# Two-layer graph attention on one core: deeper weight ring, last tiles group by group, groups finished in halves, general path in the same block

## The chip, the cores and the metric

One core of one Trainium2 chip runs the kernel. The metric is the device time of one execution in microseconds (us). The kernel before took 468.76 us, the median of three runs (467.96 to 470.11).

## What is computed

Two attention layers over a graph of 4096 nodes with 128 features, each followed by a residual and a layer norm. `adj` is 4096 x 4096 int32, about 1% of it ones.

```python
# layer 0
H = x @ W_fc + b_fc
scores = (H @ w_att[:d])[:, None] + (H @ w_att[d:])[None, :] + b_att
alpha = softmax(where(adj > 0, scores, -1e9), axis=1)
x = layernorm(x + alpha @ H)
# layer 1
h = x @ W
e = (h @ a[:D])[:, None] + (h @ a[D:])[None, :]
e = where(e > 0, e, 0.01 * e)
attention = softmax(where(adj > 0, e, -1e12), axis=1)
out = layernorm(x + elu(attention @ h))
```

## The kernel before, in words

**Two paths.** `fast_path` is what runs. It also sums up whether any logit is too large, and writes that as `flag`. Behind it stand two further blocks, `general_layer` (L1036) called twice by `general_path`: in each, every engine loads `flag` and jumps over its code where it is 0, which it is for these inputs. A block ends with a barrier of all engines.

**The first 210 us** read `adj`, turn it into bytes (`store`, 32 tiles of 4096 bytes a partition), and compute layer 0.

**Layer 1.** Destination nodes lie in 8 groups of 512 columns, source nodes in 32 tiles of 128. For tile `j` ACT computes relu(fac * grow - 1) for many columns (`excess`, L417), DVE adds 1 and multiplies by the mask byte (`mask_in`, L685), and PE adds features(tile) x weights to one PSUM bank per group. The *first share* covers groups 0 to 4, the *second share* groups 5 to 7: 32 tiles of 128 x 1536 weights, three matmuls each, and each fp32 matmul shows as two rows of the trace (L935). A weight tile sits in one of `DEEP = 3` slots (`late_ring`); ACT may fill tile j's slot once PE has used tile j-3. Its feature tile is made on POOL by `late_features(j)`: a 128 x 127 TENSOR_SCALAR (L315) and a one-column COPY (L317), under the same rule of three.

**Groups 0 to 4 are finished inside the second share**, in an order written out by hand on each engine. With q = j // 2, for group g:
- PE: `project(g)` (L954, four fp32 matmuls) behind tile 4g+1.
- DVE: `invert(g)` (L707, L708) behind mask 4g+3; `elu(g)` (L712) behind mask 4g+5; `statistics(g)` (L723, L726) between masks 4g+6 and 4g+7; `norm(g)` (L731, then four TENSOR_SCALAR at L735) behind mask 4g+8.
- ACT: `elu_parts(g)` (four exps L445, four relus L448) behind excess 4g+4.
- POOL: `residual(g)` (L308, y + x, 128 x 512) behind features 4g+6; `root(g)` (L301, L303: variance + eps, then to the power -0.5) behind features 4g+7.
- SP: one store of the group (L253).

The flag is finished there too: behind tile 26 PE sums it (L1026), and DVE copies it (L812) behind mask 29 after a wait for PE.

**Groups 5 to 7** follow when all 32 tiles are done: sums leave PSUM (L409, L679), then three projections, then inverts, elus, residuals, statistics, roots and norms of the three groups, much of it for several groups in a row, then three stores.

Of the kernel before, what the change touches and what calls it, by code (L numbers as in the profile page):

```python
# [47 lines left out]
DEEP = 3  # L48
# [26 lines left out]
def fast_path(nc, ident, flag, x_rows, adj_rows, out_rows, w_fc, b_fc, w_att, b_att, w_gat, a_gat):  # L75
    with ExitStack() as ctx:
# [14 lines left out]
        banks = ctx.enter_context(nc.psum_tensor("banks", [P, 8, BANK], F32))  # L91
        store = sb("store", [P, TILES, N], U8)
# [40 lines left out]
        feats = at("feats", [P, 2 + DEEP, D], F32, adj_at + 12 * KB)  # L133

        ring = ((ring_00, ring_01), (ring_10, ring_11))
        late_ring = (ring_20, ring_00, ring_10)
# [29 lines left out]
        def rows_of(first):  # L166
# [29 lines left out]
            "chain", "var_ready", "var_step", "rstd_ready", "shift_ready", "out_act", "out_dve", "out_done"))  # L196

# [36 lines left out]

        block = ctx.enter_context(nc.Block())

        @block.sync
        def _(sp):
# [10 lines left out]
            for g in range(GROUPS):  # L249
                sp.wait_ge(out_dve, g + 1)  # L250
                if g >= NB:
                    sp.wait_ge(out_act, g - NB + 1)
                sp.dma_start(out_rows[:, 2 * g:2 * g + 2, :],  # L253
                             y[:, rows(g), :].rearrange("p (q b) f -> p q (b f)", b=2)).then_inc(out_done, 16)
            sp.wait_ge(out_done, 16 * GROUPS)

        @block.gpsimd
        def _(pool):
# [52 lines left out]
            def late_features(j):  # L311
                u = 2 + j % DEEP
                if j >= DEEP:
                    pool.wait_ge(used, NC * (TILES - 1) + j - DEEP + 1)
                nc.gpsimd.tensor_scalar(feats[:, u, 0:D - 1], x_sb[:, j, 0:D - 1], low[:, j:j + 1], nlow[:, j:j + 1],  # L315
                                        ALU.mult, ALU.add)
                nc.gpsimd.tensor_copy(feats[:, u, D - 1:D], low[:, j:j + 1]).then_inc(late_feats_ready, 1)  # L317
# [18 lines left out]
            for g in range(NB + 1, GROUPS - 1):  # L336
                residual(g)
            for g in range(NB, GROUPS):
                root(g)

        @block.scalar
        def _(act):
# [63 lines left out]
            def sums_off(share):  # L406
                for g in range(NB * share, GROUPS if share else NB, 2):
                    act.wait_ge(acc_done, g + 1)
                    nc.scalar.copy(sums_of(g), acc_of(g)).then_inc(sums_act, 1)  # L409
# [21 lines left out]
            def second_share(j):  # L431
                if j == 0:
                    act.wait_ge(grown, GROUPS)
                elif j < DEEP:
                    act.wait_ge(*((used, NC * (TILES - 2) + 1) if j == 1 else (acc_done, 3)))
                else:
                    act.wait_ge(used, NC * (TILES - 1) + j - DEEP + 1)
                excess(j, late_ring[j % DEEP][:, :], grow_b[:, :])
# [79 lines left out]
            sums_off(1)  # L518
            for g in range(NB, GROUPS):
                elu_parts(g)  # L520
            for g in range(NB, GROUPS):
                act.wait_ge(shift_ready, g + 1)
                for t in range(GROUP * g, GROUP * g + GROUP // 2):
                    last = nc.scalar.activation(y[:, t, :], y[:, t, :], ACT.Identity, bias=shift[:, t:t + 1],
                                                scale=rstd[:, t:t + 1])
                last.then_inc(out_act, 1)

        @block.vector
        def _(dve):
# [146 lines left out]
            def sums_off(share):  # L676
                for g in range(NB * share + 1, GROUPS if share else NB, 2):
# [3 lines left out]
            def mask_in(q, u, to, first, end, count):  # L681
                dve.wait_ge(excess_ready, count)
                r = to[:, :].rearrange("p (t l) -> p t l", l=P)
# [4 lines left out]
            def mask_part(q, u, c):  # L688
                mask_in(q, u, ring[u][c], *PARTS[c], NC * (2 * q + u) + c + 1)
# [6 lines left out]
            def second_share(q, u):  # L696
                j = 2 * q + u
                mask_in(q, u, late_ring[j % DEEP], NB, GROUPS, NC * TILES + j + 1)
# [16 lines left out]
            def add_residual(g):  # L715
                dve.wait_ge(elu_ready, g + 1)
                chained(nc.vector.tensor_tensor(y[:, rows(g), :], y[:, rows(g), :], x_sb[:, rows(g), :], ALU.add))

            def statistics(g):
                if g not in (NB, GROUPS - 1):  # L720
                    dve.wait_ge(y_ready, g + (g < NB))
# [7 lines left out]
            def norm(g):  # L729
# [4 lines left out]
                for t in range(GROUP * g + (0 if g < NB else GROUP // 2), GROUP * (g + 1)):  # L734
                    last = nc.vector.tensor_scalar(y[:, t, :], y[:, t, :], rstd[:, t:t + 1], shift[:, t:t + 1],  # L735
                                                   ALU.mult, ALU.add)
                last.then_inc(out_dve, 1)

# [78 lines left out]
            sums_off(1)  # L817
            for g in range(NB, GROUPS):
                invert(g)
            elu(NB)  # L820
            add_residual(NB)
            statistics(NB)
            for g in range(NB + 1, GROUPS):
                elu(g)
            add_residual(GROUPS - 1)
            for g in range(NB + 1, GROUPS):
                statistics(g)
            for g in range(NB, GROUPS):
                norm(g)

        @block.tensor
        def _(pe):
# [93 lines left out]

            def second_share(j):
# [4 lines left out]
                last = j == TILES - 1  # L932
                for g in range(NB, GROUPS):
                    at_ = (g - NB) * BANK
                    ins = nc.tensor.matmul(acc_of(g), feats[:, 2 + j % DEEP, :], late_ring[j % DEEP][:, at_:at_ + BANK],  # L935
                                           start=j == 0, stop=last)
                    if last:
                        ins.then_inc(acc_done, 1)
                if not last:
                    ins.then_inc(used, 1)  # L940

            def project(g):
# [3 lines left out]
                if g == NB:  # L946
                    pe.wait_ge(sums_act, 5)
                    pe.wait_ge(sums_dve, 3)
                if slot(g) == 2:
                    pe.wait_ge(flag_ready, 1)  # L950
                elif g >= 2:
# [70 lines left out]
            for q in range(PAIRS):  # L1022
                second_share(2 * q)
                if q == FLAG_PAIR:
# [3 lines left out]
                second_share(2 * q + 1)  # L1028
                if q % 2 == 0 and q // 2 < NB:
                    project(q // 2)  # L1030
            for g in range(NB, GROUPS):
                project(g)


def general_layer(nc, ident, flag, x, x_sb, h_sb, adj, out, w, bias, att_row, b_att, masked, leaky):
# [4 lines left out]

    tag = f"general{int(leaky)}_"
    with ExitStack() as ctx:
        sb = lambda name, shape, dt: ctx.enter_context(nc.sbuf_tensor(name, shape, dt))
        sem = lambda name: ctx.enter_context(nc.semaphore(name))
        w_sb, bias_sb, b_att_sb = sb(tag + "w", [P, D], F32), sb(tag + "bias", [P, D], F32), sb(tag + "b_att", [P, 1], F32)
        att_sb = sb(tag + "att", [P, 2, D], F32)
        d_row = sb(tag + "d_row", [P, N], F32)
        logit, mask, adj_t = sb(tag + "logit", [P, N], F32), sb(tag + "mask", [P, N], F32), sb(tag + "adj", [P, N], I32)
        xt, xT, ht = sb(tag + "xt", [P, D], F32), sb(tag + "xT", [P, P], F32), sb(tag + "ht", [P, D], F32)
        prod, sd = sb(tag + "prod", [P, 2, D], F32), sb(tag + "sd", [P, 2], F32)  # L1050
        s_all = sb(tag + "s", [P, TILES], F32)
        neg_max, total, linv = sb(tag + "neg_max", [P, 1], F32), sb(tag + "total", [P, 1], F32), sb(tag + "linv", [P, 1], F32)
        weightsT = sb(tag + "wT", [P, 2, GROUP * P], F32)
        y, z = sb(tag + "y", [P, D], F32), sb(tag + "z", [P, D], F32)
# [211 lines left out]
```

## Time and profile before

| what | value |
|---|---|
| median of 3 runs | 468.76 us |
| profiled execution, its time | 469.58 us |
| its span in the trace | 467.6 us |
| second share, first to last matmul | 352.2 to 444.5 us |
| last store issued, landed | 460.4 us, about 462.2 us |
| PE busy over the span | 417.3 us (89%) |
| DVE, ACT, POOL busy | 342.8, 337.6, 105.7 us |

Times in the views are from the span's start. The profiled execution took 2.0 us more than its span, and 0.8 us more than the median of the runs. A row of a timeline merges neighbouring instructions of a line; the bracket at its end is the engine's idle time before it and who ended it.

### The profile page before, as it was taken

What the parts mean: (1) busy time and instruction counts of PE and PEld (TensorE: products, weight loads), DVE (VectorE), ACT (ScalarE), POOL (GpSimd) and SP (SyncE); (2) the same over time, 40 slices, a digit from 0 to 9 for tenths busy, and PEclk for the clock granted to TensorE, in tenths of its full rate; (3) what the DMA queues carried; (4) which work ended last, traced back from release to release, by engine and by line L of the source; (5) the groups of instructions that cost most, each with busy time, mean ns of one, the idle gap of its engine ahead of it and who ended that gap; (6) DMA issues with size and microseconds to landing.
All of it is one profiled execution on the core that took longest, in us unless ns stands there. A gap on an engine that the chain in (4) does not pass through costs nothing.

```text
span 467.6 us, 5770 instructions
## 1 busy us (share of the span) xinstructions
PE 417.3 (89%) x1804; PEld 257.7 (55%) x1804; DVE 342.8 (73%) x621; ACT 337.6 (72%) x410; POOL 105.7 (23%) x146
## 2 busy tenths in 40 slices
PE   3949999999999998969999999999999999989920
PEld 2847877878787786835444444444444444434420
DVE  1598878989898896727677666766785888887563
ACT  2447788888888988588679787787787666675352
POOL 1350002112020211010330000000003866669222
PEclk9987999999999999989999999999999999999975
DMA  8959999999997979500000000000000000000002
GB/s 289 409 175 337 406 409 407 408 410 407 407 409 276 381 286 347 189 0 1 0 0 1 0 0 0 0 0 0 0 1 0 0 23 24 22 22 24 0 1 69
DMA packets 23043, 71.78 MB, mean 154 GB/s; under 512 B 2277, under 2 KB 6632, under 8 KB 23016
## 3 DMA queue, kind: packets, MB, share of 16 engines
q1 hardware_dynamic: 22864, 71.38, 40.1%
q8 instruction: 14, 0.23, 0.2%
q14 instruction: 13, 0.11, 0.1%
q10 hardware_dynamic: 152, 0.07, 0.1%
HBM read 69.34 MB, written 2.10 MB: 153 GB/s over the span
## 4 chain that ended last, share of the span: by engine, by line
PE 65%; DVE 13%; ACT 10%; POOL 6%; issue 3%; DMA 2%; ACTq 0%; DVEq 0%; POOLq 0%
PE banks L915 26%; PE banks L873 23%; PE banks L935 7%; PE banks L860 5%; DVE ring L685 5%; POOL y L308 3%; DVE mask L542 2%; ACT ring L417 2%; ACT y L445 2%; ACT ring L380 2%; ACT ring L448 2%; DMA adj_sb<-in_adj 1%; DVE stats L723 1%; PE banks L847 1%; PE banks L888 1%
## 5 line engine op out<-in xcount | busy, mean ns | idle before, releaser
L685 DVE SCALAR_TENSOR_TENSOR ring<-ring,store 128x1536 f32<-128x1536 f32 x96 | 150.6, 1578 | 60.1 <-ACT ring L417 59.3
L915 PE MATMUL banks<-ring,feats 128*128 128x512 f32 x320 | 139.9, 598 | 5.4 <-ACT feats L414 4.2
L873 PE MATMUL banks<-ring,feat 128*128 128x512 f32 x512 | 128.6, 404 | 4.7 <-ACT ring L380 4.7
L873 PEld LDWEIGHTS banks<-ring,feat 128*128 128x128 f32 x512 | 96.1, 193 | 25.6 <-issue 5.2
L915 PEld LDWEIGHTS banks<-ring,feats 128*128 128x128 f32 x320 | 61.0, 192 | 81.7 <-issue 71.7
L417 ACT ACTIVATE ring<-grow_a,minus,fac 128x1536 f32<-128x1536 f32 x64 | 92.5, 1452 | 18.4 <-PE banks L915 18.3
L935 PE MATMUL banks<-ring,feats 128*128 128x512 f32 x192 | 85.8, 596 | 2.8 <-DVE ring L685 2.3
L373 ACT COPY store<-banks 128x2048 uint16<-128x2048 uint16 x32 | 59.7, 1864 | 20.9 <-PE banks L860 20.9
L380 ACT CAST ring<-store 128x1024 fp32r<-128x1024 uint8 x64 | 64.5, 1049 | 3.7 <-PE banks L873 2.9
L417 ACT ACTIVATE ring<-grow_b,minus,fac 128x1536 f32<-128x1536 f32 x32 | 52.9, 1680 | 18.7 <-PE banks L935 18.7
L935 PEld LDWEIGHTS banks<-ring,feats 128*128 128x128 f32 x192 | 35.3, 190 | 48.8 <-issue 46.2
L610 DVE CAST ring<-store 128x1024 fp32r<-128x1024 uint8 x64 | 44.1, 690 | 20.1 <-ACT store L373 11.5
L315 POOL TENSOR_SCALAR feats<-x_sb,low,nlow 128x127 f32<-128x127 f32 x32 | 29.1, 911 | 130.0 <-PE banks L935 120.8
L542 DVE TENSOR_SCALAR mask<-store 128x1024 uint8<-128x1024 int32 x72 | 47.4, 701 | 0.0
L860 PE MATMUL banks<-ident,mask 128*128 128x128 bf16 x512 | 37.7, 224 | 9.2 <-DVE mask L542 9.2
L280 POOL TENSOR_TENSOR var<-mv,eps 128x4 f32<-128x4 f32 x8 | 5.1, 634 | 167.5 <-DVE mv L642 167.5
L542 DVE TENSOR_SCALAR mask<-adj_sb 128x1024 uint8<-128x1024 int32 x56 | 39.9, 745 | 2.8 <-DMA adj_sb<-in_adj 2.6
L860 PEld LDWEIGHTS banks<-ident,mask 128*128 128x128 bf16 x512 | 30.2, 99 | 17.8 <-DVE mask L542 8.9
L308 POOL TENSOR_TENSOR y<-y,x_sb 128x512 f32<-128x512 f32 x6 | 13.3, 2224 | 24.8 <-DVE y L712 24.8
L412 ACT ACTIVATE feats<-x_sb,nlow,low 128x127 f32 (+1 forms) x32 | 15.7, 491 | 2.2 <-PE banks L915 0.5
L445 ACT ACTIVATE y<-banks,linv 128x128 f32<-128x128 f32 x32 | 9.3, 391 | 8.9 <-DVE linv L708 8.9
L275 POOL TENSOR_TENSOR feat<-store,feat 128x512 fp32r<-128x512 f32 x8 | 10.5, 1324 | 21.9 <-ACT feat L368 21.9
(118 smaller groups left out, 269.9 us busy)
## 6 DMA issues: line engine op xcount, KB each, us to landing
store<-in_adj SPq DMA_DIRECT2D x72, 512.0 KB, 7.2
adj_sb<-in_adj SPq DMA_DIRECT2D x56, 512.0 KB, 6.8
x_sb<-in_x SPq DMA_DIRECT2D x4, 512.0 KB, 5.6
out_x<-y SPq DMA_DIRECT2D x8, 256.0 KB, 2.2
store<-in_L_gnn_W_fc SPq DMA_DIRECT2D x1, 64.0 KB, 2.0
store<-in_L_gnn_W ACTq DMA_DIRECT2D x1, 64.0 KB, 3.8
store<-in_L_gnn_w_att ACTq DMA_DIRECT2D x1, 1.0 KB
store<-in_L_gnn_a ACTq DMA_DIRECT2D x1, 1.0 KB
```

The costliest lines, as they stand in the source:

```text
L308: nc.gpsimd.tensor_tensor(y[:, rows(g), :], y[:, rows(g), :], x_sb[:, rows(g), :], ALU.add).then_inc(y_ready, 1)
L315: nc.gpsimd.tensor_scalar(feats[:, u, 0:D - 1], x_sb[:, j, 0:D - 1], low[:, j:j + 1], nlow[:, j:j + 1], ALU.mult, ALU.add)
L373: nc.scalar.copy(store[:, rows(g), c * QW:(c + 1) * QW].bitcast(U16), turned[:, k % 2].rearrange("p t q l -> p t (q l)").bitcast(U16)).the ...
L380: nc.scalar.copy(ring_slot(n), masks(k, n)).then_inc(grown_act, 1)
L417: nc.scalar.activation(to, source, ACT.Relu, bias=minus1[:, :], scale=fac[:, bass.ds(j, 1)]).then_inc(excess_ready, 1)
L542: nc.vector.tensor_scalar(mask8[:, i % 6, :], landing(i), 0.0, float(MASK_BYTE), ALU.is_gt, ALU.mult).then_inc(converted, 1)
L610: nc.vector.tensor_copy(ring_slot(n), masks(k, n)).then_inc(grown_dve, 1)
L685: nc.vector.scalar_tensor_tensor(out=r, in0=r, scalar=1.0, in1=m, op0=ALU.add, op1=ALU.mult).then_inc(weights_ready, 1)
L860: last = nc.tensor.transpose(turned[:, k % 2, t, m, :], rows_[:, m * P:(m + 1) * P], ident16[:, :])
L873: last = nc.tensor.matmul(acc[:, g % 2, :], feat[:, 2 * q + b, part, :], ring1[:, n, b * GROUP * P:(b + 1) * GROUP * P], start=(q == 0 and ...
L915: ins = nc.tensor.matmul(acc_of(g), feats[:, u, :], ring[u][c][:, at_:at_ + BANK], start=isinstance(j, int) and j == 0, stop=last)
L935: ins = nc.tensor.matmul(acc_of(g), feats[:, 2 + j % DEEP, :], late_ring[j % DEEP][:, at_:at_ + BANK], start=j == 0, stop=last)
```

## The change

Six edits, all in layer 1 and behind it.

1. **Slots.** Tiles 0 and 1 keep two of the old slots; tiles from 2 on use 12 new ones in `store`, in the bytes of groups 0 to 4, which are free once the last first-share mask is done (new waits on `weights_ready`). Features get as many. `excess(j)` and `late_features(j)` of j >= 14 wait for PE's tile j-12.
2. **Norms of groups 0 to 4** are split: DVE does two tiles, ACT two (`norm` on ACT, behind excess 4g+11).
3. **x + 1** for groups 5 to 7 is made on POOL (`plus_one`, a 128 x 512 TENSOR_SCALAR), behind `late_features(2q+1)`, and `root(4)` for the first, at q = 11, 12, 13.
4. **Last five tiles.** Tiles 0 to 26 go as before. Tiles 27 to 31 are done for group 5, then 6, then 7, with `project(5)` and `project(6)` behind tile 28 of the next group.
5. **Groups 5 to 7 in halves**, one group after the other: y = max(sum/l + x + 1, min(exp, 1) + x), two tiles at a time.
6. **General path in the same block**: each engine loads the flag at the end of its own program and jumps over both layers.

```diff
-DEEP = 3
+DEEP = 12
+LATE = 5
...
@@ SP
-            for g in range(GROUPS):
+            for g in range(NB):
                 sp.wait_ge(out_dve, g + 1)
-                if g >= NB:
-                    sp.wait_ge(out_act, g - NB + 1)
+                sp.wait_ge(out_act, g + 1)
                 sp.dma_start(...)
-            sp.wait_ge(out_done, 16 * GROUPS)
+            for g in range(NB, GROUPS):
+                for h in range(2):
+                    sp.wait_ge(late_normed, 2 * (g - NB) + h + 1)
+                    if g == GROUPS - 1 and h == 1:
+                        sp.wait_ge(last_normed, 1)
+                    sp.dma_start(...)
+            sp.wait_ge(flag_ready, 1)
+            redo = sp.value_load(flag[0:1, 0:1])
+            sp.wait_ge(out_done, 16 * (GROUPS + GROUPS - NB))
+            with sp.If(redo != 0):
+                for layer in general:
+                    layer.sync(sp)
...
@@ POOL
             def late_features(j):
-                u = 2 + j % DEEP
-                if j >= DEEP:
+                if j == 2:
+                    pool.wait_ge(weights_ready, NC * TILES)
+                if j >= DEEP + 2:
                     pool.wait_ge(used, NC * (TILES - 1) + j - DEEP + 1)
...
                 late_features(2 * q + 1)
                 if g < NB:
                     root(g)
-            for g in range(NB + 1, GROUPS - 1):
-                residual(g)
+                if q in (11, 12, 13):
+                    plus_one(q - 11 + NB)
             for g in range(NB, GROUPS):
-                root(g)
+                for h in range(2):
+                    late_roots(g, h)
...
@@ ACT
                 second_share(2 * q + 1)
                 if q == 0:
                     sums_off(0)
-            sums_off(1)
-            for g in range(NB, GROUPS):
-                elu_parts(g)
...
+                if q % 2 == 1 and 1 < q // 2 < NB + 2:
+                    norm(q // 2 - 2)
+            sums_off(NB)
+            late_exps(NB)
+            late_exps(NB + 1)
+            late_norm(NB, 0)
+            late_norm(NB, 1)
+            sums_off(GROUPS - 1)
+            late_norm(NB + 1, 0)
+            late_exps(GROUPS - 1)
+            late_norm(NB + 1, 1)
+            late_norm(GROUPS - 1, 0)
+            late_norm(GROUPS - 1, 1)
...
@@ DVE
+            def linear(g, h):
+                if h == 0:
+                    dve.wait_ge(late_exp, 2 * (g - NB) + 1)
+                dve.wait_ge(x1_plus, g - NB + 1)
+                dve.wait_ge(linv_ready, g + 1)
+                for n in (2 * h, 2 * h + 1):
+                    t = GROUP * g + n
+                    last = nc.vector.scalar_tensor_tensor(out=y[:, t, :], in0=slots(g)[:, n, 0:D], scalar=linv[:, t:t + 1],
+                                                          in1=y[:, t, :], op0=ALU.mult, op1=ALU.add)
+                last.then_inc(late_linear, 1)
...
+            def finish(g):
+                for h in range(2):
+                    curved(g, h)
+                    late_statistics(g, h)
+                for h in range(2):
+                    late_shifts(g, h)
...
-            sums_off(1)
-            for g in range(NB, GROUPS):
+            invert(NB)
+            linear(NB, 1)
+            linear(NB, 0)
+            sums_off(NB + 1)
+            finish(NB)
+            for g in range(NB + 1, GROUPS):
                 invert(g)
...
+                linear(g, 1)
+                linear(g, 0)
+                finish(g)
+            last_tile = TILES - 1
+            dve.wait_ge(late_shift, 2 * NB2)
+            nc.vector.tensor_scalar(y[:, last_tile, :], ...).then_inc(last_normed, 1)
...
@@ PE
-            for q in range(PAIRS):
-                second_share(2 * q)
-                if q == FLAG_PAIR:
+            for j in range(TILES - LATE):
+                second_share(j)
+                if j == 2 * FLAG_PAIR:
                     pe.wait_ge(bad_ready, 1)
...
             for g in range(NB, GROUPS):
-                project(g)
+                for j in range(TILES - LATE, TILES):
+                    if g == NB:
+                        pe.wait_ge(late_feats_ready, j + 1)
+                        pe.wait_ge(weights_ready, NC * TILES + j + 1)
+                    late_weighted(j, g)
+                    if g > NB and j == TILES - LATE + 1:
+                        project(g - 1)
+            project(GROUPS - 1)
```

`curved(g, h)` is a SCALAR_TENSOR_TENSOR and a TENSOR_TENSOR of 128 x 256, `late_statistics` two BATCH_NORM_STATS and two aggregates, `late_shifts` one short instruction behind a wait for POOL's `late_roots(g, h)` (the two instructions of `root` on two columns). `late_exps(g)` on ACT is four exps, the third behind `linear(g, 1)`; `late_norm(g, h)` normalizes two tiles.

## Rows read from the trace of the kernel before

**Rows 1.** The page's part 4: the chain that ended last, by engine.
```profile
PE 65%; DVE 13%; ACT 10%; POOL 6%; issue 3%; DMA 2%; ACTq 0%; DVEq 0%; POOLq 0%
```

**Rows 2.** Groups by line and shape, 352 to 468 us (count | busy us, mean ns | idle).
```profile
L935 PE MATMUL banks<-ring,feats 128*128 128x512 f32 x192 | 85.8, 596 | 2.8 <-DVE ring L685 2.3 <-POOL feats L317 0.3
L685 DVE SCALAR_TENSOR_TENSOR ring<-ring,store 128x1536 f32<-128x1536 f32 x30 | 52.4, 1754 | 12.7 <-ACT ring L417 12.6
```

**Rows 3.** The chain of waits in time order, one cycle (start us, us, what).
```profile
377.81 2.72 POOL y L308
380.55 0.89 DVE stats L723 x4
381.45 0.38 DVE mv L726 x4
381.83 1.64 DVE ring L685
383.80 1.14 ACT y L445 x4
384.94 1.03 ACT ring L448 x4
385.97 1.56 ACT ring L417
387.56 1.76 DVE ring L685
389.32 0.61 DVE y L712
390.00 2.72 POOL y L308
```

**Rows 4.** The timeline, first cycle (start us, us, engine, line, instruction, idle before).
```profile
363.56 1.67 ACT L417 ACTIVATE ring<-grow_b,minus,fac 128x1536 f32<-128x1536 f32 x1 [0.77 <-PE banks L935]
...
367.06 1.26 POOL L308 TENSOR_TENSOR y<-y,x_sb 128x512 f32<-128x512 f32 x1
```

**Rows 5.** The timeline of DVE and POOL, about tiles 12 and 24 to 26.
```profile
383.68 1.74 DVE L685 SCALAR_TENSOR_TENSOR ring<-ring,store 128x1536 f32<-128x1536 f32 x1
...
384.64 1.11 POOL L315 TENSOR_SCALAR feats<-x_sb,low,nlow 128x127 f32<-128x127 f32 x1
...
420.19 2.41 POOL L303 TENSOR_TENSOR rstd<-var,minus_half 128x4 f32<-128x4 f32 x1
...
422.61 0.46 POOL L315 TENSOR_SCALAR feats<-x_sb,low,nlow 128x127 f32<-128x127 f32 x1
...
423.86 3.43 DVE L685 SCALAR_TENSOR_TENSOR ring<-ring,store 128x1536 f32<-128x1536 f32 x2
...
423.98 3.56 POOL L315 TENSOR_SCALAR feats<-x_sb,low,nlow 128x127 f32<-128x127 f32 x1
```

**Rows 6.** The timeline of PE, tiles 24 to 26 and 27 to 31.
```profile
423.28 7.99 PE L935 MATMUL banks<-ring,feats 128*128 128x512 f32 x18 [0.26 <-POOL feats L317]
...
431.32 13.14 PE L935 MATMUL banks<-ring,feats 128*128 128x512 f32 x30
```

**Rows 7.** PE behind an idle stretch, and a window table (clock in the column PEclk, 0.50).
```profile
205.80 4.28 PE L915 MATMUL banks<-ring,feats 128*128 128x512 f32 x6 [4.22 <-ACT feats L414]
...
205.80:208.70 2.90, 2.90 (x4) 1.34 (x5) 0.87 (x3) 2.90 (x5) 0.00 (x0) 0.50 0.00 0
```

**Rows 8.** The timeline of the tail: projections, and a root's second instruction.
```profile
445.14 2.95 PE L954 MATMUL banks<-w_out,grow_b 128*128 128x129 f32 x24 [0.68 <-ACT grow_b L409]
...
457.81 1.02 POOL L303 TENSOR_TENSOR rstd<-var,minus_half 128x4 f32<-128x4 f32 x1
```

**Rows 9.** SP's last stores, and SP's waits (who waited: us in total, times, longest).
```profile
458.43 1.96 SPq L253 DMA_DIRECT2D out_x<-y  x3
...
SPq L1042 <- PEq L1042: 3.7, 2, 3.0
SPq L76 <- DMA out_x<-y: 1.8, 1, 1.8
```

More of the change, by code:

```diff
@@ L406, in sums_off @@
             def sums_off(share):
-                for g in range(NB * share, GROUPS if share else NB, 2):
+                for g in (0, 2, 4) if share == 0 else (share,):
                     act.wait_ge(acc_done, g + 1)
@@ L517, in _ @@
                     sums_off(0)
-            sums_off(1)
-            for g in range(NB, GROUPS):
-                elu_parts(g)
-            for g in range(NB, GROUPS):
[L522 to L526, printed above, removed]
+                if q % 2 == 1 and 1 < q // 2 < NB + 2:
[11 more added lines that the diff above has]
+            late_norm(GROUPS - 1, 1)
+            act.wait_ge(flag_ready, 1)
+            with act.If(act.value_load(flag[0:1, 0:1]) != 0):
+                for layer in general:
+                    layer.scalar(act)
         @block.vector
@@ L676, in sums_off @@
             def sums_off(share):
-                for g in range(NB * share + 1, GROUPS if share else NB, 2):
+                for g in (1, 3) if share == 0 else (share,):
                     dve.wait_ge(acc_done, g + 1)
@@ L816, in _ @@
                     invert(g)
-            sums_off(1)
-            for g in range(NB, GROUPS):
-                invert(g)
[L820 to L829, printed above, removed]
+            invert(NB)
[4 more added lines that the diff above has]
+            for g in range(NB + 1, GROUPS):
+                invert(g)
+                linear(g, 1)
[3 more added lines that the diff above has]
+            dve.wait_ge(late_shift, 2 * NB2)
+            nc.vector.tensor_scalar(y[:, last_tile, :], y[:, last_tile, :], rstd[:, last_tile:TILES],
+                                    shift[:, last_tile:TILES], ALU.mult, ALU.add).then_inc(last_normed, 1)
+            dve.wait_ge(flag_ready, 1)
+            with dve.If(dve.value_load(flag[0:1, 0:1]) != 0):
+                for layer in general:
+                    layer.vector(dve)
         @block.tensor
@@ L931, in second_share @@
                     pe.wait_ge(grown, GROUPS)
-                last = j == TILES - 1
                 for g in range(NB, GROUPS):
[L934 to L940, printed above, removed]
+                    last = late_weighted(j, g)
+                last.then_inc(used, 1)
             def project(g):
@@ L1027, in _ @@
                                      ).then_inc(bad_summed, 1)
-                second_share(2 * q + 1)
-                if q % 2 == 0 and q // 2 < NB:
-                    project(q // 2)
+                if j % 4 == 1 and j // 4 < NB:
+                    project(j // 4)
             for g in range(NB, GROUPS):
-                project(g)
[L1035 to L1043, printed above, removed]
-        sem = lambda name: ctx.enter_context(nc.semaphore(name))
[L1045 to L1054, printed above, removed]
-        mean, var, std = sb(tag + "mean", [P, 1], F32), sb(tag + "var", [P, 1], F32), sb(tag + "std", [P, 1], F32)
-        eps = sb(tag + "eps", [P, 1], F32)
-        ps = ctx.enter_context(nc.psum_tensor(tag + "ps", [P, 6, BANK], F32))
@@ new lines, in _ @@
+                for j in range(TILES - LATE, TILES):
[6 more added lines that the diff above has]
+            project(GROUPS - 1)
+            pe.wait_ge(flag_ready, 1)
+            with pe.If(pe.value_load(flag[0:1, 0:1]) != 0):
+                for layer in general:
+                    layer.tensor(pe)
@@ L1225, in general_path @@
[L1225 to L1234 removed]
+            dve.wait_ge(landed, 16 * LOADS)
```

441 lines of the change are left out of this document (271 added, 170 removed).

## The prediction

> **What bounds the kernel now.** I read the chain of waits first: 65% of the span is PE [rows 1]. The second share is nearly so: its 192 matmul rows start every 0.43 us when nothing is late (18 in 7.99 us and 30 in 13.14 us [rows 6], less the last row's overlap), so 32 tiles take 82.5 us, five projections 4.5, together 87; from 352.2 to 444.5 us it took 92.3. Only about 5 us of waiting can be won there. The mean of 596 ns [rows 2] counts overlap and misleads.
>
> The chain in time order says where those 5 us come from [rows 3]. One cycle, four tiles, runs from POOL's residual at 377.81 to the next at 390.00: 12.2 us, where PE needs 4 x 2.58 + 0.9 = 11.2. It goes residual 2.7, statistics 1.3, mask 1.6, invert, exps and relus 2.2, excess 1.6, mask 1.8, elu 0.6, residual. No step waits for a slot or for PE; they stand in program order on DVE, ACT and POOL. After the five groups come eight PE-bound tiles, then 15.5 us of finishing to the last store at 460.0, landing, and barriers to 467.6.
>
> **Slots, groups 0 to 4.** More slots don't touch that cycle: excess(4g+5) still stands behind `elu_parts(g)`, statistics still between two masks. Norm's split takes two of four DVE operations from where DVE waits for ACT anyway, and ACT has the time (four excesses 6.5, exps and relus 2.2, norm about 0.9: 9.6 of 12.2 us): nothing. Only the first cycle waited for slots (ACT 0.77 us for PE [rows 4]; the residual there also started late behind a POOL feature). I take 0.6 us earlier, bounds 0 and 1.3. So mask 24 ends at 421.1 instead of 421.7, and `root(4)`, which ended at 420.19 + 2.41 = 422.60 [rows 5], ends at 422.0.
>
> **x + 1, and features 24.** Here I expect the loss. Before, features(24) began right at `root(4)`'s end (422.61, 0.46 us [rows 5]) and PE started tile 24 at 423.28 [rows 6]. Now `plus_one(5)` stands in between: 512 columns on POOL, price from the residual of that size without company, 1.26 us [rows 4], plus 0.2 for DVE's two norms, so to 423.4. What follows depends on how DVE's masks treat POOL. Features of 0.46 us took 1.11 when a mask had begun before (383.68 to 385.42; they ended at 385.75, 0.33 behind it), and 3.56 when two masks stood back to back (423.86 to 427.29; ended at 427.54, 0.25 behind the second) [rows 5]. POOL stands still while a mask runs, and at the seam of two masks it gets only 0.33 - 0.25 = 0.08 us.
>
> Before, three slots spaced the masks and left gaps. Now ACT has all excesses to tile 29 done by about 426, the slots are free (tile 29 needs PE's tile 17), so DVE runs masks 25 to 29 without a gap, at 1.67 us each from 423.4 to 431.8. Then it stops by itself: the flag's copy behind mask 29 waits for PE's tile 26. Features(24) needs 0.33 us without a mask; four seams give 0.32, so it and its copy end with the fifth mask. So PE, done with tile 23 at 422.1, gets tile 24 at about 431.9: **8.6 us late** against 423.28. The bounds: 0.9 (POOL unhindered: plus_one, then features, 424.2) and 9.2 (no progress at all at seams). I take 8.6, by the nearest row, the 3.56. Behind it POOL runs alone: features 25 and 26, with the second x + 1 (0.6, 1.3, 0.6 us), come well before PE asks.
>
> The Trainium skill's page "SBUF — State Buffer", section "Who interferes with whom", speaks against this: the shared port pair goes to whichever instruction issues first, for the whole of it, so a waiting POOL instruction would get it at the next seam. The row doesn't agree: the features issued at 423.98, before the mask that began at 425.5, and still finished behind it. By the page's rule the sum would be that of rival 1.
>
> **Clock.** PE now idles 9.8 us. After an idle stretch of 4.22 us PE's six rows took 4.28 us, at a granted clock of 0.50, the lower level [rows 7], where six at 0.43 are 2.6: **1.7 us**, bounds 0 and 2.5. So tile 26 and the flag's sum, at 431.3 before, end at 441.6.
>
> **The last five tiles and the finish**, counted from that moment, S. Before: S to the last store's issue 431.3 to 460.0, 28.7 us. After:
> - DVE gets the flag at S+0.2, does masks 30 and 31 (1.75, 1.67); tile 31 of group 5 waits for that, and group 5 is complete at S+4.8 instead of 4.3.
> - Groups 6 and 7 take 4.3 + 0.9 each (project inside), so matmuls end at S+15.1. DVE, not PE, sets the end, as follows.
> - project(5) is done at S+7.4. Per group DVE then does in order: invert 0.4 (in rows 3 mask end to exps 0.33); `linear(g,1)`, then two exps on ACT (0.65, from four in 1.14 [rows 3]), `linear(g,0)`: 1.2 (estimate, 0.25 to 0.3 for each of 128 columns, as the statistics' four in 0.89); two halves of curved and statistics at 1.6 each (two steps of 0.46, from elu's 0.61 for 512 columns; two statistics 0.5; two aggregates 0.2): 3.2; then the root of the second half, variance 0.2 and power 1.02 [rows 8] with links 1.5, and shifts 0.2. That is 6.5 us, and the next `invert` stands behind the shifts. POOL's root, 1.5 us, is exposed three times.
> - Group 5 also waits for group 6's sums before its halves (1.5 us). So S + 7.4 + 0.2 + 3 x 6.5 + 1.5 + 0.6 for the last norm and links = **S+29.2**. ACT's copy of group 7's sums stands behind group 5's norms, and project(7) (a third of 2.95 [rows 8], some more at the low clock) ends about S+21, before invert(7) at S+22: nothing.
>
> So the new tail is 0.5 us longer: it starts 7.5 us earlier than before but takes 8 longer, since three groups follow one another where before their steps ran abreast. Bounds: -1.5 (the power on two columns at half price) and +2.
>
> **The end.** The last stores were issued by 460.4 and landed 1.8 later, at 462.2 [rows 9]; the other 5.4 us to the span's end are three barriers and two rounds of loading the flag and jumping, of which SP waited 3.7 for PE [rows 9], once for 3.0. Now the loads and PE's jump lie ahead of the end, and one barrier of about 0.4 us remains: **-5.0**. Bounds: -5.2, and -2.3 if SP's jump costs what PE's long one did, which no row shows for SP. The six half-size stores cost nothing; five go under DVE's work.
>
> **Sum.** 8.6 + 1.7 + 0.5 - 5.0 = +5.8 (the first cycle's 0.6 is already in the 8.6). The profiled execution's 469.58 becomes 475.4; it stood 0.8 above the median, so 474.6. With the terms' bounds the case runs from 471.5 to 477.
>
> **Rivals.** About 0.5%, 2.3 us, is what a measurement of this kernel can tell from no change.
> 1. *POOL gets in at each seam.* Features(24) pass at 425.1, their copy a mask later, features(25) at 430.8, x + 1 and features(26) when DVE stops at the flag; S is 437 to 438 with a slow PE start, and +0.5 - 5.0 makes +1.2 to +2.2: 470.5. For it: the power began at 420.19 [rows 5], so the short instruction ahead of it had got through between masks 23 and 24. Against: the 3.56.
> 2. *Not slower: POOL never starves.* If masks 25 to 29 leave gaps, as before (0.46 for features 27), because DVE waits for ACT, features(24) come at 424.2, S is 432.0, and 0.7 + 0.5 - 5.0 = -3.8: 465.0. It decides where features(24) end: below about 428 the time is no longer above before's, below 425 it is clearly under. For it: more DVE gaps than I count, any of over 0.4 us lets features through. Against: slots and excesses are there in time.
> 3. *The general path still costs.* SP's jump over both layers takes the 3 us that PE's took: +2.7 on any case; on mine 477.
> 4. *The change doesn't do what it says for the slots*: that is part of my forecast, as the 12.2 us cycle stays.
>
> **How the numbers follow.** My case 0.50 (with rival 3 on it 0.05 more), rival 1 0.18, rival 2 0.27. Slower by over 0.5% (above 471.1) holds my case and a little of rival 1: 0.56; within it most of rival 1 and the slow edge of rival 2: 0.17; faster 0.27. The range goes from rival 2's middle to the upper bound of my case, 464.5 to 477; my case alone 471.5 to 477.
>
> **What would show it.** In the profile after: a PE gap of 8 to 10 us ahead of tile 24, ended by POOL's features; one L315 row of 6 to 8 us beside five masks back to back; a low clock behind it; 12.2 us cycles in groups 0 to 4 as before; the flag copied at about 441; the last store about 29 us behind that; 2.5 us from its issue to the span's end. I am wrong if PE never waits for POOL at tile 24, or if cycles fall to 11.2, or if the tail from the flag is under 25 us.

## The result and the profile after

The change makes the kernel **slower**: 473.08 us, median of 6 runs (472.8 to 475.52), against 468.36 for the kernel before on the same chip. The ratio is 1.0105, 95% interval 1.0072 to 1.0138. The prediction was 474.6.

The profiled executions took 469.58 and 473.02 us. The second share began anywhere from 348.5 to 353.4 us in the eleven profiles used here, though the kernels differ little ahead of it. So all kernels below are compared by stage (us, read from the timelines of one profile each), by that profile's own marks: the start of the second share, tile 24's first matmul, PE's sum of the flag, the issue of the last store, and the span's end.

| profile | share to tile 24 | tile 24 to flag | flag to last store | last store to end |
|---|---|---|---|---|
| before | 71.1 | 7.9 | 28.8 | 7.5 |
| after | 80.0 | 9.4 | 27.8 | 2.1 |

The stages add up to +8.9 + 1.5 - 1.0 - 5.4 = +4.0, and the second share began 0.6 earlier in its span: the 3.4 us between the two profiled times.

**The loss** stands where [rows 5, 6] showed features(24) at 422.61 and tile 24 at 423.28. Before, masks 27 and 28 each began behind a wait for ACT, and the features made about them took 0.46 us (at 427.65 and 429.74). DVE's timeline before:

```profile
427.86 1.86 DVE L685 SCALAR_TENSOR_TENSOR ring<-ring,store 128x1536 f32<-128x1536 f32 x1 [0.57 <-ACT ring L417]
430.43 1.76 DVE L685 SCALAR_TENSOR_TENSOR ring<-ring,store 128x1536 f32<-128x1536 f32 x1 [0.72 <-ACT ring L417]
```

POOL's timeline after:

```profile
419.05 2.41 POOL L333 TENSOR_TENSOR rstd<-var,minus_half 128x4 f32<-128x4 f32 x1
421.45 1.51 POOL L361 TENSOR_SCALAR y<-x_sb 128x512 f32<-128x512 f32 x1
422.95 8.45 POOL L347 TENSOR_SCALAR deep_feats<-x_sb,low,nlow 128x127 f32<-128x127 f32 x1
431.35 0.18 POOL L349 COPY deep_feats<-low 128x1 f32<-128x1 f32 x1
431.52 0.46 POOL L347 TENSOR_SCALAR deep_feats<-x_sb,low,nlow 128x127 f32<-128x127 f32 x1
...
455.40 0.69 POOL L357 TENSOR_TENSOR rstd<-var,minus_half 128x2 f32<-128x2 f32 x1
```

DVE's timeline of the same kernel:

```profile
421.49 0.59 DVE L812 SCALAR_TENSOR_TENSOR shift<-mv,rstd 128x4 f32<-128x4 f32 x1 [0.91 <-POOL rstd L333]
422.12 0.92 DVE L816 TENSOR_SCALAR y<-y,rstd,shift 128x128 f32<-128x128 f32 x2
422.63 8.43 DVE L771 SCALAR_TENSOR_TENSOR deep_ring<-deep_ring,store 128x1536 f32<-128x1536 f32 x5
...
441.25 0.15 DVE L935 CAST flag<-banks 1x1 int32<-1x1 f32 x1 [10.19 <-PE banks L1162]
...
456.13 0.16 DVE L852 SCALAR_TENSOR_TENSOR shift<-mv,rstd 128x2 f32<-128x2 f32 x1 [1.03 <-POOL rstd L357]
```

And PE's, from the start of the second share:

```profile
351.58 5.31 PE L1057 MATMUL banks<-ring,feats 128*128 128x512 f32 x12
...
431.59 9.50 PE L1057 MATMUL banks<-deep_ring,deep_feats 128*128 128x512 f32 x18 [9.72 <-POOL deep_feats L349]
441.02 0.19 PE L1162 MATMUL banks<-one,bad 128*1 128x1 f32 x2
...
447.53 1.05 PE L1090 MATMUL banks<-w_out,grow_b 128*128 128x129 f32 x8
```

An operation that takes 0.46 us takes 8.45, beside five masks that follow each other without a gap (8.43 us for five). It ends at 431.40, 0.34 behind the fifth. PE waits 9.72 us for it, and DVE then waits 10.19 for PE, since the flag's copy stands behind mask 29. The next features take 0.46 again: the masks have stopped.

The chain of waits holds the same features, and shows the cycle of groups 0 to 4 unchanged: 376.63 to 388.84 is 12.2 us, as in [rows 3].

```profile
376.63 2.72 POOL y L338
...
388.84 2.73 POOL y L338
...
422.96 8.44 POOL deep_feats L347
```

The busy time by stretch gives the granted clock (the number ahead of the DMA share) once PE starts again, 0.62 and then 1.00:

```profile
431.59:435.60 4.01, 4.01 (x6) 1.89 (x7) 0.00 (x0) 0.00 (x0) 4.01 (x8) 0.62 0.02 4
435.60:441.20 5.60, 5.60 (x16) 2.23 (x14) 0.00 (x0) 0.00 (x0) 2.93 (x9) 1.00 0.00 0
```

**The gain** is the end. The last store is issued at 468.82 and the span ends 2.1 us later, at 470.95. SP's waits no longer hold the 3.7 us for PE of [rows 9]; one of 0.5 is left:

```profile
SPq L1411 <- PEq L1411: 0.5, 1, 0.5
```

### The profile page after: what moved, and what is told of

The parts are those of the page before. It is cut to its first block, busy times and chain, and to the rows that moved or that the text cites. A ratio compares the mean times of both kernels' runs of the same rounds, so it can differ in the third digit from the quotient of the medians.

```text
span 470.9 us, 5774 instructions
## 1 busy us (share of the span) xinstructions
PE 419.6 (89%) x1804; PEld 258.9 (55%) x1804; DVE 343.5 (73%) x628; ACT 338.6 (72%) x413; POOL 111.5 (24%) x154
## 4 chain that ended last, share of the span: by engine, by line
PE 61%; DVE 15%; ACT 9%; POOL 8%; issue 3%; DMA 3%; ACTq 0%; POOLq 0%; DVEq 0%
PE banks L1044 26%; PE banks L1002 22%; PE banks L1057 5%; PE banks L989 4%; DVE deep_ring L771 3%; POOL y L338 3%; DVE mask L628 3%; DMA adj_sb<-in_adj 2%; POOL deep_feats L347 2%; ACT deep_ring L467 2%; DVE ring L771 2%; ACT ring L430 2%; PE banks L976 1%; ACT y L522 1%; ACT ring L525 1%
## 5 line engine op out<-in xcount | busy, mean ns | idle before, releaser
L1044 PE MATMUL banks<-ring,feats 128*128 128x512 f32 x320 | 141.1, 602 | 5.4 <-ACT feats L464 4.2
L771 DVE SCALAR_TENSOR_TENSOR ring<-ring,store 128x1536 f32<-128x1536 f32 x66 | 98.3, 1501 | 48.6 <-ACT ring L467 47.8
L1044 PEld LDWEIGHTS banks<-ring,feats 128*128 128x128 f32 x320 | 61.2, 193 | 82.0 <-issue 72.0
L1057 PE MATMUL banks<-deep_ring,deep_feats 128*128 128x512 f32 x180 | 82.1, 605 | 12.2 <-POOL deep_feats L349 9.7
L1057 PEld LDWEIGHTS banks<-deep_ring,deep_feats 128*128 128x128 f32 x180 | 33.5, 194 | 54.9 <-issue 42.8
L771 DVE SCALAR_TENSOR_TENSOR deep_ring<-deep_ring,store 128x1536 f32<-128x1536 f32 x30 | 51.8, 1746 | 10.2 <-ACT deep_ring L467 10.2
L696 DVE CAST ring<-store 128x1024 fp32r<-128x1024 uint8 x64 | 44.0, 689 | 18.2 <-ACT store L423 11.8
L347 POOL TENSOR_SCALAR deep_feats<-x_sb,low,nlow 128x127 f32<-128x127 f32 x30 | 26.4, 882 | 103.8 <-DVE ring L771 103.8
L467 ACT ACTIVATE deep_ring<-grow_b,minus,fac 128x1536 f32<-128x1536 f32 x30 | 48.2, 1690 | 0.0
L522 ACT ACTIVATE y<-banks,linv 128x128 f32<-128x128 f32 x20 | 5.7, 368 | 14.2 <-DVE linv L794 14.2
```

Source lines behind the costliest of these rows:

```text
L347: nc.gpsimd.tensor_scalar(to[:, 0:D - 1], x_sb[:, j, 0:D - 1], low[:, j:j + 1], nlow[:, j:j + 1], ALU.mult, ALU.add)
L467: nc.scalar.activation(to, source, ACT.Relu, bias=minus1[:, :], scale=fac[:, bass.ds(j, 1)]).then_inc(excess_ready, 1)
L696: nc.vector.tensor_copy(ring_slot(n), masks(k, n)).then_inc(grown_dve, 1)
L771: nc.vector.scalar_tensor_tensor(out=r, in0=r, scalar=1.0, in1=m, op0=ALU.add, op1=ALU.mult).then_inc(weights_ready, 1)
L1044: ins = nc.tensor.matmul(acc_of(g), feats[:, u, :], ring[u][c][:, at_:at_ + BANK], start=isinstance(j, int) and j == 0, stop=last)
L1057: ins = nc.tensor.matmul(acc_of(g), late_feats(j), late_ring(j)[:, (g - NB) * BANK:(g - NB + 1) * BANK], start=j == 0, stop=j == TILES - 1)
```

## The experiments

All change the kernel after, but for the slots alone, which change the kernel before. Each ratio is to the kernel before on the same chip. Stage times are in us, from one profile of each kernel, in the columns of the table above.

| kernel | median | ratio to before, interval | to tile 24 | to flag | to store | to end |
|---|---|---|---|---|---|---|
| x + 1 early | 467.08 | 0.9967, 0.9933 to 1.0001 | 70.6 | 16.1 | 27.8 | 2.1 |
| lead of three | 471.40 | 1.0059, 1.0035 to 1.0083 | 75.0 | 10.3 | 29.9 | 2.1 |
| features ahead | 463.30 | 0.9871, 0.9845 to 0.9896 | 70.1 | 8.1 | 29.5 | 2.1 |
| own blocks | 477.75 | 1.0189, 1.0162 to 1.0216 | 80.0 | 9.7 | 27.8 | 7.3 |
| roots covered | 462.37 | 0.9855, 0.9825 to 0.9885 | 70.1 | 8.1 | 27.2 | 2.1 |
| last tiles in order | 467.67 | 0.9988, 0.9962 to 1.0013 | 70.1 | 8.1 | 33.4 | 2.2 |
| slots alone | 471.34 | 1.0045, 1.0027 to 1.0063 | 70.5 | 11.8 | 28.9 | 7.1 |
| both together | 462.55 | 0.9868, 0.9838 to 0.9898 | 72.6 | 7.8 | 26.4 | 2.2 |
| x + 1 in the gaps | 461.73 | 0.9827, 0.9796 to 0.9857 | 71.4 | 7.8 | 26.3 | 2.2 |

**1. x + 1 early.** Is it `plus_one(5)` that makes features(24) late, or the masks?

```diff
-                if q in (11, 12, 13):
-                    plus_one(q - 11 + NB)
+                if q == 2:
+                    for late in range(NB, GROUPS):
+                        plus_one(late)
```

> The changed kernel with the three x + 1 instructions moved on POOL to behind features 5, where POOL lies idle (352 to 364 us); nothing else. Theory (masks back to back lock POOL out, and x + 1 only puts features(24) on the wrong side of that run): features 24 and 25 now get through ahead of mask 25, and features(26) is caught instead until mask 29 ends, near 431. PE waits about 4 us at tile 26 and not 9.7 at tile 24; the flag's copy moves from 441.2 to about 435; the time falls by about 6, to 467 us. Rival (x + 1 alone is the cause, without it POOL keeps up): no PE wait for POOL, flag near 430, 461 to 462 us. Rival (the finish on DVE sets the end anyway): no change, 473.

Measured 467.08. Features(24) got through, and features(25) was caught instead: PE waits 6.19 us at tile 25, where about 4 at tile 26 were expected. POOL's timeline (features 24 and 25), then DVE's, then PE's (tile 24, then 25 and 26):

```profile
418.40 0.46 POOL L347 TENSOR_SCALAR deep_feats<-x_sb,low,nlow 128x127 f32<-128x127 f32 x1
...
419.00 8.91 POOL L347 TENSOR_SCALAR deep_feats<-x_sb,low,nlow 128x127 f32<-128x127 f32 x1
```

```profile
419.14 8.43 DVE L772 SCALAR_TENSOR_TENSOR deep_ring<-deep_ring,store 128x1536 f32<-128x1536 f32 x5
```

```profile
419.07 2.84 PE L1058 MATMUL banks<-deep_ring,deep_feats 128*128 128x512 f32 x6 [0.26 <-POOL deep_feats L349]
428.10 7.10 PE L1058 MATMUL banks<-deep_ring,deep_feats 128*128 128x512 f32 x12 [6.19 <-POOL deep_feats L349]
```

So x + 1's place decides which features are caught, not whether any are. One tile more in hand when it happens is worth 2.8 us up to the flag (86.6 from the share's start, not 89.4). The medians differ by 6.0. In the two profiles the other 3 us lie ahead of the second share (it begins at 348.53, not 351.58), where nothing was moved, so the hit on 467 is partly luck.

**2. Lead of three.** Same order on POOL, but masks 25 to 29 spaced as by the old three slots.

```diff
+                elif j in (24, 25, 26, 27):
+                    act.wait_ge(used, NC * (TILES - 1) + j - 3 + 1)
```

> The changed kernel, but ACT's excess of tiles 24 to 27 waits for PE's tile three before it, as with the three slots of before; x + 1 stays where the change put it. Theory (it is the slots' lead that lets masks run back to back): DVE has to stop behind mask 26, near 426, features(24) end there and not at 431.4, PE starts tile 24 near 426.6 after 4.8 us of waiting, flag near 436, time about 468. Rival (the place of x + 1 in POOL's order alone is the cause): features(24) end at 431.4 as before and the time stays at 473.

Features(24) now meets two masks and takes 3.44, ending 0.34 behind the second (423.55 + 3.42 = 426.97). Tile 24 starts 5.0 us earlier in the share than after:

```profile
423.87 3.44 POOL L347 TENSOR_SCALAR deep_feats<-x_sb,low,nlow 128x127 f32<-128x127 f32 x1
```

```profile
427.50 10.34 PE L1059 MATMUL banks<-deep_ring,deep_feats 128*128 128x512 f32 x18 [4.71 <-POOL deep_feats L349]
```

```profile
423.55 3.42 DVE L773 SCALAR_TENSOR_TENSOR deep_ring<-deep_ring,store 128x1536 f32<-128x1536 f32 x2
434.43 1.76 DVE L773 SCALAR_TENSOR_TENSOR deep_ring<-deep_ring,store 128x1536 f32<-128x1536 f32 x1 [7.46 <-ACT deep_ring L467]
```

With two masks in a row instead of five, PE waits 4.71 us instead of 9.72. The total missed, 471.4 where 468 was expected. Behind the wait PE's eighteen rows took 10.34 us instead of 9.50. The spaced masks also come late behind the flag (DVE waits 7.46 for ACT), PE waits three times for them, and the stage to the last store takes 2.1 us more.

**3. Features ahead.** Masks and slots as after, but POOL makes features eight tiles ahead (`AHEAD = 8`), so none is due while the masks run.

```diff
-                late_features(2 * q)
+                if q == 0:
+                    for j in range(AHEAD):
+                        late_features(j)
+                if 2 * q + AHEAD < TILES:
+                    late_features(2 * q + AHEAD)
...
-                late_features(2 * q + 1)
+                if 2 * q + AHEAD < TILES:
+                    late_features(2 * q + AHEAD + 1)
```

> The changed kernel with POOL making features eight tiles ahead of their place in its order (features 2q+8 and 2q+9 where 2q and 2q+1 stood), so that all are made before x + 1 and before the long run of masks; masks, x + 1 and everything else stay. Theory: PE no longer waits for POOL, tile 24 starts near 421.7, the flag comes at about 431, when mask 29 is done, masks 30 and 31 hold PE for about 1 us, group 5 is complete near 435.8 instead of 446, the time falls by about 10 to 463, below the kernel before. Rival (the finish on DVE sets the end anyway): falls by less than 3.

Measured 463.3, as expected: 9.8 us under the kernel after. The five masks run as in the kernel after (8.43), and POOL is starved as there, only now it is the second x + 1 that stands still, for 9.47 us, and nobody waits for it yet. PE's timeline, then POOL's (the three x + 1 together, then the second alone) and DVE's:

```profile
420.70 10.86 PE L1063 MATMUL banks<-deep_ring,deep_feats 128*128 128x512 f32 x24 [0.98 <-DVE deep_ring L777]
431.49 0.19 PE L1168 MATMUL banks<-one,bad 128*1 128x1 f32 x2
431.61 2.84 PE L1063 MATMUL banks<-deep_ring,deep_feats 128*128 128x512 f32 x6
434.93 1.10 PE L1063 MATMUL banks<-deep_ring,deep_feats 128*128 128x512 f32 x2 [0.48 <-DVE deep_ring L777]
437.01 2.81 PE L1063 MATMUL banks<-deep_ring,deep_feats 128*128 128x512 f32 x6 [0.99 <-DVE deep_ring L777]
```

```profile
423.09 13.04 POOL L362 TENSOR_SCALAR y<-x_sb 128x512 f32<-128x512 f32 x3
...
424.58 9.47 POOL L362 TENSOR_SCALAR y<-x_sb 128x512 f32<-128x512 f32 x1
```

```profile
424.27 8.43 DVE L777 SCALAR_TENSOR_TENSOR deep_ring<-deep_ring,store 128x1536 f32<-128x1536 f32 x5
...
432.69 4.18 DVE L777 SCALAR_TENSOR_TENSOR deep_ring<-deep_ring,store 128x1536 f32<-128x1536 f32 x2
```

The way to the flag is 11.2 us shorter than after; 1.7 us are given back behind it: masks 30 and 31 start 0.9 later behind PE's sum, since mask 29 now ends after it, and take 4.18 instead of 3.40 beside an x + 1; PE waits 0.48 and 0.99 for them.

**4. Own blocks.** The general layers go back behind the block, as before (same `If` per engine, in a block for each layer).

```diff
-            with sp.If(redo != 0):
-                for layer in general:
-                    layer.sync(sp)
...
+        first_block.close()
+        for layer in general:
+            with nc.Block() as block:
+                @block.sync
+                def _(sp):
+                    with sp.If(sp.value_load(flag[0:1, 0:1]) != 0):
+                        layer.sync(sp)
...
```

> The changed kernel with the general path's two layers in blocks of their own behind the first, each engine loading the flag at the head of each block, as before the change. Theory: everything to the last store is as in the changed kernel, and two flag rounds, PE's long jump among them, and two barriers come back: 5.0 us more, 478. Rival (the flag loads and jumps cost as much inside the block, or the new code's place costs time earlier): less than 2 us more.

Measured 477.75; the last store to the span's end takes 7.3 us instead of 2.1, so moving the path is worth 5.2. SP's waits hold PE's jump again, 3.2 us of it at once:

```profile
SPq L1162 <- PEq L1162: 4.0, 2, 3.2
```

**5. Roots covered.** On top of run 3: the shifts of a group wait for POOL's root only behind the next group's invert and linear, so its 1.03 us wait is covered; ACT's two steps move accordingly.

```diff
@@ ACT
+            sums_off(GROUPS - 1)
             late_norm(NB, 0)
             late_norm(NB, 1)
-            sums_off(GROUPS - 1)
-            late_norm(NB + 1, 0)
             late_exps(GROUPS - 1)
+            late_norm(NB + 1, 0)
...
@@ DVE
-                for h in range(2):
-                    late_shifts(g, h)
...
                 linear(g, 1)
                 linear(g, 0)
+                for h in range(2):
+                    late_shifts(g - 1, h)
                 finish(g)
+            for h in range(2):
+                late_shifts(GROUPS - 1, h)
```

> The kernel with features eight tiles ahead, and in the finish DVE's shifts of groups 5 and 6 moved behind the next group's invert and linear (ACT copies group 7's sums ahead of group 5's norms, and does group 7's exps ahead of group 6's norms). Theory (in the finish DVE's order sets the end, and POOL's root is exposed once a group): two of the three waits of DVE for POOL's root, 1.0 us each and the links, go; the last store comes about 2.3 us sooner after the flag, 461.0 us. Rival (PE's project(7), which ended about 454, or ACT's copies set the end): less than 1 us.

Flag to store went from 29.5 to 27.2, the expected 2.3. Of the three waits of 1.03 one is left, in DVE's timeline:

```profile
458.21 0.16 DVE L858 SCALAR_TENSOR_TENSOR shift<-mv,rstd 128x2 f32<-128x2 f32 x1 [1.03 <-POOL rstd L358]
```

The profiled executions, 465.13 and 463.12, are 2.0 us apart, the medians, 463.30 and 462.37 (461.0 was expected), only 0.9; with a front part that varies by up to 5 us between profiles, the stage is the better measure.

**6. Last tiles in order.** On top of run 3: tiles 27 to 31 each for all three groups, then the three projections.

```diff
-            for g in range(NB, GROUPS):
-                for j in range(TILES - LATE, TILES):
+            for j in range(TILES - LATE, TILES):
...
+                for g in range(NB, GROUPS):
                     late_weighted(j, g)
-                    if g > NB and j == TILES - LATE + 1:
-                        project(g - 1)
-            project(GROUPS - 1)
+            for g in range(NB, GROUPS):
+                project(g)
```

> The kernel with features eight tiles ahead, but the last five tiles for all three groups at once as before the change, then the three projections; the finish in halves stays. Theory: group 5 is complete 8 us later, invert(5) about 5.5 us later, one wait of 0.9 for group 6's sums goes, so the flag-to-last-store stretch grows from 29.5 to about 34 and the time from 463.3 to 468. So the finish group by group needs the last tiles group by group. Rival (the order of the last tiles is worth little, because the finish is long in any case): under 2 us more.

PE is through with the tiles earlier (thirty rows in 13.14 us, as in [rows 6]) and the kernel ends later: flag to store 33.4 instead of 29.5, where about 34 was expected. With halves that follow one another, the early project of group 5 is worth 3.9 us.

```profile
430.33 13.14 PE L1063 MATMUL banks<-deep_ring,deep_feats 128*128 128x512 f32 x30
443.31 1.05 PE L1096 MATMUL banks<-w_out,grow_b 128*128 128x129 f32 x8
```

**7. Slots alone.** The kernel before with edit 1 only.

```diff
-DEEP = 3
+DEEP = 12
...
+        def late_ring(j):
+            return (ring_20, ring_00)[j][:, :] if j < 2 else deep_ring[:, (j - 2) % DEEP, :]
...
-                excess(j, late_ring[j % DEEP][:, :], grow_b[:, :])
+                excess(j, late_ring(j), grow_b[:, :])
```

> The kernel before with the 14 weight and feature slots alone: no x + 1, old order of the last tiles, old finish, old general path. Theory: mask 25 to 29 back to back catch features(26), as in the run with x + 1 moved early, where the flag came 86.6 us after the second share began instead of 79.0; so the slots alone cost 7 to 8 us, 476. Rival (the slots are harmless, or win back part of the 5 us that PE waits in the second share): 467 to 468.

The sign came as expected, the size didn't: 471.34, +2.1 us by the ratio where 7 were expected. POOL's timeline, DVE's and PE's:

```profile
420.08 5.15 POOL L325 TENSOR_SCALAR deep_feats<-x_sb,low,nlow 128x127 f32<-128x127 f32 x1
425.18 1.70 POOL L327 COPY deep_feats<-low 128x1 f32<-128x1 f32 x1
426.86 1.98 POOL L325 TENSOR_SCALAR deep_feats<-x_sb,low,nlow 128x127 f32<-128x127 f32 x1
```

```profile
419.97 8.53 DVE L697 SCALAR_TENSOR_TENSOR deep_ring<-deep_ring,store 128x1536 f32<-128x1536 f32 x5
```

```profile
426.93 4.34 PE L947 MATMUL banks<-deep_ring,deep_feats 128*128 128x512 f32 x6 [2.13 <-POOL deep_feats L327]
```

The same five masks, but features(26) ended at 425.23, in the middle of the run (about three masks of 1.7 in), the copy a mask later. POOL got in at seams here. What decides whether it does is open. The expectation also leaned on run 1 catching features(26); there it was features(25).

**8 and 9. Both together, and x + 1 in the gaps.** Run 5 with x + 1 as in run 1; then run 5 with the three x + 1 spread over the cycles.

```diff
-                if q in (11, 12, 13):
-                    plus_one(q - 11 + NB)
+                if q in (4, 6, 8):
+                    plus_one(q // 2 - 2 + NB)
```

> Features eight tiles ahead, roots covered, and x + 1 early (behind features 5's place, near 355 us). Theory: mask 25 begins about 0.8 us earlier, and masks 30 and 31 no longer share with x + 1 (4.2 us for the two before, 3.4 alone), so PE's waits of 0.5 and 1.0 us at tiles 30 and 31 shrink: 1 to 1.5 us under the run with the roots covered, about 459.7. Rival: x + 1 now delays masks at the start of the second share and the gain is lost.

> The kernel of the fifth run (features eight tiles ahead, roots covered), with the three x + 1 put at q = 4, 6 and 8, behind POOL's features and ahead of the next group's residual, where POOL stood idle 2.8 us in every cycle of the fifth run (bracket before each residual: 2.81 to 2.82). In the eighth run, at q = 2 in one go, they took 6.65 us at 359.46, held up features 13 and the first residual, and tile 24 started 2.5 us later in the share (72.62 instead of 70.12), while the finish was 0.9 us shorter (26.36 instead of 27.22). Theory: it is the place and not the work that cost this; each x + 1 takes 1.5 to 3 us, no residual starts late, tile 24 starts 70.1 us into the share, and the finish stays at 26.4: 0.9 us under the fifth run's 462.4, so 461.5. Rival: an x + 1 meets a mask, takes over 3 us and holds up the residual behind it, in three cycles: up to 1.5 us each, tile 24 at 71 to 74, and the time 462.5 to 465.

Run 8 measured 462.55 where 459.7 was expected, run 9 461.73 where 461.5 was. Both shortened the finish by 0.9 (26.4 and 26.3 for 27.2): masks 30 and 31 no longer meet an x + 1. Both paid before tile 24. In run 8 the three x + 1 stood in front of the first residual, which ended 18.0 us into the share, not 15.6. In run 9 each x + 1 took its undisturbed 1.51, but the features behind it ran into DVE's masks (POOL's timeline):

```profile
373.80 1.51 POOL L362 TENSOR_SCALAR y<-x_sb 128x512 f32<-128x512 f32 x1
375.31 3.68 POOL L348 TENSOR_SCALAR deep_feats<-x_sb,low,nlow 128x127 f32<-128x127 f32 x1
...
379.10 1.27 POOL L339 TENSOR_TENSOR y<-y,x_sb 128x512 f32<-128x512 f32 x1
```

Three cycles of 12.6 instead of 12.2 us make the 1.25 us that tile 24 is later than in run 5 (71.4 for 70.1). The rival named the right mechanism at the wrong size: 0.4 a cycle, not 1.5, because the residual, delayed past the mask, then took 1.27 instead of 2.7. So 461.73 lies near the forecast without its theory: tile 24 came 1.3 later than it said. Runs 5, 8 and 9 overlap in their intervals; run 9 has the lowest median, by its ratio 1.7% under the kernel before.

## Why the prediction was right

**Right: features(24) behind `plus_one(5)`, caught by masks 25 to 29.** The gap ahead of tile 24, its releaser, the single long features row and the flag's copy at 441.25 (441.6 plus a link was predicted) came as described. Run 3 shows the cause: with features made early and all else kept, the way to the flag is 11.2 us shorter. Run 1 shows that x + 1 alone is not the cause, run 2 that a shorter run of masks makes a shorter delay (run 7 has five masks and its features row took 5.15, so the number alone doesn't fix it), and run 7 that the slots by themselves are a loss. Edit 2, which the prediction put at nothing, bears on which features are caught. It takes two of DVE's four norms from in front of mask 25. With all four (run 7) mask 25 began 1.26 us behind root(4)'s end and features(25) got through; with two (run 1) it began 0.74 behind, and features(25) was caught. No run changes edit 2 alone.

**Size of it.** Predicted 8.6, measured 431.59 - 423.28 = 8.3 by the clock of the span, or 8.9 from the share's start. Inside it, one assumption failed: the 0.08 us of progress at each seam. After four seams features(24) still needed 0.34 us behind the fifth mask, as much as behind two masks in run 2. The 0.25 behind two masks of [rows 5], from which the 0.08 was taken, did not come again: the features made no progress at these seams, and that accounts for about the 0.3 us by which 8.9 exceeds 8.6. That the span's clock shows less than 8.6 is luck: the second share happened to begin 0.6 earlier in this profile, and the masks with it (422.63, not 423.4). The first cycle's 0.6 us was right: 70.5 to tile 24 in the slots alone, against 71.1.

**Rival 1.** The Trainium skill's page "SBUF — State Buffer", section "Who interferes with whom", says that issue order decides who blocks, and that the first to issue has the shared ports for its whole instruction. The prediction read this as POOL winning the next seam; the traces agree for some instructions only. At masks 25 to 29 the features lost all four seams in the kernel after and in runs 1 and 4, an x + 1 lost all four in runs 3, 5 and 6, and in run 2 the features lost the only one; in run 7 the features won the third, and their copy the next. A shorter instruction got in everywhere: in all eleven profiles the root's variance (128 x 4) passed at the seam of masks 23 and 24, which is what the prediction had named for this rival. In the kernel after it ended at 418.97, in the middle of two masks that ran to 420.58 (POOL's timeline, then DVE's):

```profile
417.36 1.61 POOL L331 TENSOR_TENSOR var<-mv,eps 128x4 f32<-128x4 f32 x1 [0.82 <-DVE mv L807]
```

```profile
417.19 3.39 DVE L771 SCALAR_TENSOR_TENSOR deep_ring<-deep_ring,store 128x1536 f32<-128x1536 f32 x2
```

So rival 1's mechanism exists, and in the predicted kernel too, but there not for the features. What selects the winner was not tried and stays open.

**Clock.** 1.7 predicted; the eighteen rows took 9.50 for 7.99 in [rows 6], so 1.5. The granted clock was 0.62 in the first 4 us behind the idle 9.7 us, a mixture of the two levels (1.2 and 2.4 GHz), and 1.00, the upper one, from then on.

**The tail was the mis-sized term.** S + 29.2 was predicted. From the end of the flag's sum (441.02 + 0.19) to the last store at 468.8 it is S + 27.6, so the tail shrank by 1.0 where +0.5 was expected. Project(5) ended at S + 7.4 as worked out, and group 6's sums cost 1.6 for the 1.5 (0.90 of waiting and a copy of 0.69). What was too long is the group: 6.0 us from one invert to the next (456.21 to 462.20), not 6.5, since the root on two columns exposes 1.03, not 1.5: its power takes 0.69 against 1.02 on four [rows 8]. The -1.0 lies inside the bounds, on the side of the lower, -1.5, that was named for just this power. Run 5 shows the waits by taking two of them away: 2.3 us.

**The end.** -5.0 predicted, -5.4 measured between the two kernels, -5.2 in the pair of run 4. Rival 3 fell: SP's jump costs nothing near 3 us, and 2.1 us lie between last store and end.

## What to carry to other kernels

More buffers can slow a kernel down: POOL's features had been made in the gaps between DVE's masks, so look for the instruction that uses the gaps before filling them. If an engine is starved by another, don't move its work by an instruction or two, which only picks another victim; make what PE needs several tiles ahead, and leave under the long run what nobody is waiting for. And judge a reordering of a tail by when the last stage's first input is ready, not by when PE is done: run 6 was through with its tiles earlier and ended 4 us later.

## What the runs showed that was not expected

- **The features can lose to a mask that begins after them.** In run 1 features(25) began at 419.00, the first of five masks at 419.14; features took 8.91 us. One of DVE's norms was still running then (its two end at 419.23, below), so they may have lost to the norm first. (Starts on POOL are rough in a profile; the 8.91 doesn't hang on the 0.14.)
- **Seams differ.** Five masks in a row held the features for all four seams in the kernel after and in runs 1 and 4, and let them in at the third in run 7 (8.53 us for the five masks instead of 8.43).
- **The contention goes both ways.** While POOL ran x + 1 at 421.45, DVE's shift took 0.59 and two norms 0.92; in run 1, with no x + 1 there, DVE's timeline has them at 0.16 and 0.60, and x + 1 took 1.51 where it met them, as it does alone (1.49 to 1.50 later in the kernel after).

```profile
418.43 0.16 DVE L813 SCALAR_TENSOR_TENSOR shift<-mv,rstd 128x4 f32<-128x4 f32 x1 [0.91 <-POOL rstd L333]
418.63 0.60 DVE L817 TENSOR_SCALAR y<-y,rstd,shift 128x128 f32<-128x128 f32 x2
```
